# A fused LayerNorm, attention and MLP block on 8 cores: longer DMA runs, down-weight sums taken from the weight ring by VectorE, and a reordered start

### What does this kernel compute?

```python
# x: (32, 2048, 1024) f32, drawn from a normal distribution
# w_qkv (1536, 1024) f32, w_out (1024, 512) f32, b_out (1024,) f32
# w_gate, w_up (3072, 1024) int32, w_down (1024, 3072) int32, all in -127..127
xn = layernorm(x)                          # no scale or shift, eps 1e-5
q, k, v = split(xn @ w_qkv.T)              # 512 wide each, one head
attn = softmax(causal(q @ k.T * 512**-0.5))
a = (attn @ v) @ w_out.T + b_out
f = (silu(xn @ (w_gate/127).T) * (xn @ (w_up/127).T)) @ (w_down/127).T
out = x + a + f
```

### What does the change do?

What it does:

- DRAM tensors x_t and out are laid out as the tiles are used, so that each partition moves one run of 8 KB instead of four of 2 KB; the host permutes them. scr_gu and scr_dn are written in runs as long as the sums are.
- The gate/up quarters are cast into the tile that is stored, beside their sums, so one tile leaves in two DMAs (before: three, the raw quarters apart).
- Plain down unit n now holds all of the output chunk n, both its halves. For units 0, 1 and 2 VectorE makes the five sums from the weights that lie in the ring (add_dn), and the raw quarters are stored from the ring too; a slot is loaded anew only when they are stored. Only the fourth chunk is loaded again and added by GpSimd, one sum to a unit, in units 21 to 25.
- The residual for the second half of sequence 0 is loaded in unit 28 instead of 31. Tiles 0 to 7 of the next sequence's rows are normalised in pairs in the plain units, the first six transposed by TensorE instead of by DMA. The plain units use 6 PSUM banks instead of 8.
- In sequence 0, VectorE only makes the first guess of the reciprocal deviation; GpSimd refines it, in between issuing loads and making gate/up sums. Rows 4 to 10 are fetched as earlier tiles are normalised.
- The bf16 copy of the QKV weights is stored behind gate/up stores 10, 11 and 12 instead of at the start.

The diff, cut to its core:

```diff
-LN_UNIT_0 = {13: 0, 15: 1, 20: 2, 21: 3, 23: 4, 24: 5, 26: 6, 27: 7, 29: 8, 31: 9, 33: 10, 35: 11}
+LN_UNIT_0 = {32: 8, 33: 9, 34: 10, 35: 11}
...
-PLAIN_BANKS = (4, 5, 6, 7, 2, 3, 0, 1)
+PLAIN_BANKS = (4, 5, 2, 3, 6, 7)
...
+ROWS_PE = 6
...
-DN_PREP = {15: (0, 1), 21: (2, 3), 22: (4,), 23: (5, 6), 24: (7,), 25: (8, 9), 26: (10,), 27: (11, 12), 28: (13,), 29: (14, 15)}
-DN_CAST = {14: (0, 1), 19: (2, 3), 20: (4, 5), 22: (6, 7), 23: (8,), 24: (9, 10), 25: (11,), 26: (12, 13), 27: (14,), 28: (15,)}
...
+FROM_RING = (0, 1, 2)
+DN_PREP = {21: ((3, 0),), 22: ((3, 1),), 23: ((3, 2),), 24: ((3, 3),), 25: ((3, 4),)}
...
-GROUPS = ((0, 2), (2, 5), (5, 9), (9, 13), (13, 16))
+GROUPS = ((0, 2), (2, 4), (4, 9), (9, 13), (13, 16))
...
+FIRST_ROWS = {0: (4, 5), 1: (6,), 2: (7, 8), 3: (9, 10)}
...
+def ln_pair(s, u):
+    return (2 * (u - NQ), 2 * (u - NQ) + 1) if plain(s, u) else ()
...
     if s == 0:
-        o += [("B", 0), ("B", 1), ("G", 0), ("L", 0), ("L", 1), ("T", 0), ("B", 2), ("B", 3), ("B", 4), ("G", 1)]
-        o += [("L", 2), ("T", 1), ("L", 3), ("T", 2), ("L", 4), ("T", 3)]
+        o += [("B", 0), ("B", 1), ("G", 0), ("B", 2), ("B", 3), ("G", 1), ("L", 0), ("L", 1), ("T", 0)]
+        o += [("L", 2), ("T", 1), ("L", 3), ("T", 2), ("T", 3)]
...
     if s == 0:
-        o += [("B", 5), ("B", 6), ("B", 7), ("B", 8), ("G", 2), ("L", 5), ("T", 4)]
+        o += [("B", 4), ("B", 5), ("B", 6), ("B", 7), ("B", 8), ("G", 2), ("L", 4), ("T", 4), ("L", 5)]
...
-    x_t = nc.dram_tensor("x_t", [NSEQ, D, T], F32, kind="ExternalInput").ap()
+    x_t = nc.dram_tensor("x_t", [NSEQ, 2, 4, 128, 2048], F32, kind="ExternalInput").ap()
...
-    out = nc.dram_tensor("out", [NSEQ, D, T], F32, kind="ExternalOutput").ap()
+    out = nc.dram_tensor("out", [NSEQ, 2, 4, 128, 2048], F32, kind="ExternalOutput").ap()
...
-        def raw_gu(idx):
+        def stage_gu(idx):
             r = idx % 3
             if idx >= GU_FIRST:
-                return accb[:, r * 4608: r * 4608 + 2048]
-            return tmpb[:, 4096 + r * 2048: 4096 + (r + 1) * 2048] if r < 2 else xs[:, 7680: 9728]
-        def sum_gu(idx):
+                return accb[:, r * 4608: r * 4608 + 3584]
+            return xs[:, r * 3584:(r + 1) * 3584] if r < 2 else tmpb[:, 4096: 7680]
+        def rest_gu(idx):
             r = idx % 3
             if idx >= GU_FIRST:
...
-        def raw_dn(n):
-            return accb[:, (n % 4) * 4096: (n % 4) * 4096 + 1792]
-        def sum_dn(n):
-            return accb[:, (n % 4) * 4096 + 1792: (n % 4) * 4096 + 4032]
-        def plain_w(n, q2):
-            w0 = slot_of(0, NQ + n) * 7168 + q2 * 3584
+                return accb[:, r * 4608 + 3584:(r + 1) * 4608]
+            return xs[:, 7168 + r * 1024: 7168 + (r + 1) * 1024]
+        def plain_w(n, r):
+            w0 = slot_of(0, NQ + n) * 7168 + r * 3584
...
+        def quarters_dn(o):
+            if o in FROM_RING:
+                return [plain_w(o, k // 2)[:, (k % 2) * 1792:(k % 2 + 1) * 1792] for k in range(4)]
+            return [accb[:, k * 1792:(k + 1) * 1792] for k in range(4)]
+        def sum_dn(o, k):
+            if o in FROM_RING:
+                n = (5 * FROM_RING.index(o) + k) % 4
+                return tmpb[:, n * 2048: n * 2048 + 1792]
+            return accb[:, 7168 + k * 1792: 7168 + (k + 1) * 1792]
+        def sem_dn(o, k):
+            return f"DS{(5 * FROM_RING.index(o) + k) % 4 if o in FROM_RING else k % 4}"
+        def add_dn(e, o, k):
+            a11, a12, a22, a21 = quarters_dn(o)
+            a, b, op = ((a11, a12, ALU.add), (a21, a22, ALU.add), (a11, a22, ALU.add), (a21, a11, ALU.subtract), (a12, a22, ALU.subtract))[k]
+            e.tensor_tensor(sum_dn(o, k), a, b, op).then_inc(*ev("dr" if o in FROM_RING else "dp", o, k))
...
+        def ring_stored(e, o):
+            e.wait_ge(*at("dr", o, 4))
+            for n in range(2):
+                e.wait_ge(*at(f"DR{n}", o))
...
             def store(s, hf, C):
                 if s == 0 and hf == 0:
-                    q.wait_ge(*at("add", 0, 0, 2 * (C // 2) + 1, 1, C % 2))
+                    q.wait_ge(*at("add", 0, 0, 3, C // 2, C % 2))
                 else:
                     q.wait_ge(*at("add", s, hf, LAST[C], 3))
-                q.dma_start(out=out_part(out, s, C, hf),
-                            in_=acc[:, C * 2048:(C + 1) * 2048].rearrange("p (q t) -> p q t", t=512)).then_inc(*ev(f"OS{C}", s, hf, by=16))
...
 
             def gu_store(idx):
                 j, mat = divmod(idx, 2)
-                to = scr_gu[j].rearrange("p (k m c) -> p k m c", m=2, c=512)[:, :, mat, :]
                 q.wait_ge(*at("gp", idx))
-                q.dma_start(out=to[:, 0:5:2, :], in_=sum_gu(idx)[:, 0:1536].rearrange("p (k c) -> p k c", c=512)).then_inc(*ev(f"GS{idx % 3}", idx, 0, by=16))
-                q.dma_start(out=to[:, 5:7, :], in_=sum_gu(idx)[:, 1536:2560].rearrange("p (k c) -> p k c", c=512)).then_inc(*ev(f"GS{idx % 3}", idx, by=16))
-                q.dma_start(out=to[:, 1:4:2, :], in_=raw_gu(idx)[:, 0:1024].rearrange("p (k c) -> p k c", c=512)).then_inc(*ev(f"GR{idx % 3}", idx, by=16))
-            def dn_store(n):
-                o, part = divmod(n, 4)
-                col = o * 1792 + part * 448
-                q.wait_ge(*at("dp", n))
-                q.dma_start(out=scr_dn[0:5].rearrange("m p c -> p m c")[:, :, col: col + 448],
-                            in_=sum_dn(n).rearrange("p (m c) -> p m c", c=448)).then_inc(*ev(f"DS{n % 4}", n, by=16))
-                q.dma_start(out=scr_dn[5:7].rearrange("m p c -> p m c")[:, :, col: col + 448],
-                            in_=raw_dn(n)[:, 0:896].rearrange("p (m c) -> p m c", c=448)).then_inc(*ev(f"DR{n % 4}", n, by=16))
+                q.dma_start(out=scr_gu[j][:, mat * 2048:(mat + 1) * 2048], in_=stage_gu(idx)[:, 0:2048]).then_inc(*ev(f"GS{idx % 3}", idx, 0, by=16))
+                q.dma_start(out=scr_gu[j][:, 4096 + mat * 1536: 4096 + (mat + 1) * 1536], in_=stage_gu(idx)[:, 2048:3584]).then_inc(*ev(f"GS{idx % 3}", idx, by=16))
+            def dn_store_raw(o):
+                for n, k in ((0, 0), (1, 2)):
+                    if o in FROM_RING:
+                        q.wait_ge(*at(f"N{'AB'[n]}{slot_of(0, NQ + o)}", o))
+                    else:
+                        q.wait_ge(*at("RD0", o))
+                    q.dma_start(out=scr_dn[5 + n][:, o * 1792:(o + 1) * 1792], in_=quarters_dn(o)[k]).then_inc(*ev(f"DR{n}", o, by=16))
+            def dn_store(o, k):
+                q.wait_ge(*at("dr" if o in FROM_RING else "dp", o, k))
+                q.dma_start(out=scr_dn[k][:, o * 1792:(o + 1) * 1792], in_=sum_dn(o, k)).then_inc(*ev(sem_dn(o, k), o, k, by=16))
...
 
             for s in range(NSEQ):
                 if s == 0:
-                    for p in (0, 2, 1):
-                        q.wait_ge(*at(f"WQ{p}", 0))
-                        q.dma_start(out=scr_qkv[p], in_=h[:, 6144 + p * 4096: 6144 + (p + 1) * 4096]).then_inc(*ev(f"WS{p}", by=16))
                     for idx in range(GU_FIRST):
                         gu_store(idx)
+                        if idx in (10, 11, 12):
+                            p = (0, 2, 1)[idx - 10]
+                            q.wait_ge(*at(f"WQ{p}", 0))
+                            q.dma_start(out=scr_qkv[p], in_=h[:, 6144 + p * 4096: 6144 + (p + 1) * 4096]).then_inc(*ev(f"WS{p}", by=16))
                         if idx == GU_FIRST - 4:
                             weights(0, 0, 0)
...
+                    if plain(s, u) and u - NQ in FROM_RING:
+                        dn_store_raw(u - NQ)
+                        for k in range(5):
+                            dn_store(u - NQ, k)
...
+                    if past2 is not None and past2[0] == s:
+                        for ti in ln_pair(*past2):
+                            if not by_pe(s + 1, ti):
+                                xn_T(s + 1, ti)
...
-                        for C in ((C11, C12) if s > 0 else (C21, C22)):
+                        for C in ((C11, C12) if s > 0 else range(4)):
                             store(s, 0, C)
-                    for n in stored:
-                        dn_store(n)
+                    if s == 0:
+                        for o, k in DN_PREP.get(past[1], ()) if past is not None else ():
+                            if k == 0:
+                                dn_store_raw(o)
+                            dn_store(o, k)
...
             def cast_gu(idx):
                 if idx >= 3:
-                    g.wait_ge(*at(f"GR{idx % 3}", idx - 3))
+                    g.wait_ge(*at(f"GS{idx % 3}", idx - 3))
                     g.wait_ge(*at("gp", idx - 3))
-                g.dma_start(out=raw_gu(idx), in_=w_gu[idx]).then_inc(*ev(f"RW{idx % 3}", idx, by=16))
...
+            def five(idx):
+                to = [stage_gu(idx)[:, k * 512:(k + 1) * 512] for k in range(7)]
+                a22, a11, a21, a12 = to[1], to[3], rest_gu(idx)[:, 0:512], rest_gu(idx)[:, 512:1024]
```

(237 more changed lines are left out.)

155 lines of the change are left out of this document (63 added, 92 removed).

### Where does the old version spend its time?

The page is one execution under the profiler, slowest core; times in us unless marked ns, Lnnn a source line. Parts: engine busy times, 40 slices in busy tenths (PEclk is TensorE's granted clock), DMA queues, the critical chain, the costliest instruction groups (busy, mean ns, idle before and its releaser), DMA issues.

```text
span 2622.7 us, 36461 instructions; the slowest of 8 cores (2595.3 to 2622.7 us)
## 1 busy us (share of the span) xinstructions
PE 2473.4 (94%) x11641; PEld 1128.2 (43%) x11641; DVE 1471.0 (56%) x1779; ACT 773.2 (29%) x1158; POOL 688.9 (26%) x1215
## 2 busy tenths in 40 slices
PE   4798989977789999999999999999999999999999
PEld 2354434433334444444444444444444444444444
DVE  4635652355354357766673446766773436676675
ACT  2443231233314323214512423313521432401320
POOL 2761531377321011222331102222330201200110
PEclk9899999988989999999999999999999999999999
DMA  9886777799963365468564356468655455446644
GB/s 226 197 194 159 215 213 149 197 235 230 284 201 83 78 156 210 169 218 277 186 216 129 70 142 217 171 188 274 211 184 192 77 123 202 156 164 202 216 155 162
DMA packets 278904, 480.50 MB, mean 183 GB/s; under 512 B 147520, under 2 KB 193600, under 8 KB 264512
## 3 DMA queue, kind: packets, MB, share of 16 engines
q1 hardware_dynamic: 232512, 371.21, 47.5%
q10 hardware_dynamic: 27408, 76.55, 8.9%
q0 software_dynamic: 18800, 30.41, 8.0%
...
## 4 chain that ended last, share of the span: by engine, by line
PE 82%; DMA 6%; issue 3%; DVE 3%; POOL 2%; ACT 1%; ACTq 1%; SPq 1%; DVEq 0%; POOLq 0%
PE psP L737 21%; PE psS L737 15%; PE psP L836 11%; PE psS L836 11%; PE psP L693 8%; PE psS L658 4%; PE psP L700 4%; PE psP L669 3%; PE psP L863 2%; PE psS L863 2%; DMA scr_dn<-acc 1%; DMA acc<-w_dn 1%; DMA acc<-x_t 1%; PE psS L669 1%; DVE tmp L1007 1%
## 5 line engine op out<-in xcount | busy, mean ns | idle before, releaser
L1007 DVE SCALAR_TENSOR_TENSOR tmp<-psP,tmp 128x1024 f32<-128x1024 f32 x288 | 352.7, 1225 | 348.4 <-PE psP L737 301.7
L737 PE MATMUL psS<-xs,wr 128*128 128x512 bf16 x2304 | 528.6, 379 | 5.4 <-ACT h L1181 5.4
L737 PE MATMUL psP<-xn,wr 128*128 128x512 bf16 x1536 | 370.1, 385 | 38.2 <-DVE h L1031 32.0
L607 POOL TENSOR_TENSOR h<-tmp,sil 128x512 bf16<-128x512 f32 x96 | 111.1, 1158 | 1042.2 <-ACT sil L1216 1029.4
L1007 DVE SCALAR_TENSOR_TENSOR tmp<-psS,tmp 128x1024 f32<-128x1024 f32 x288 | 350.5, 1217 | 44.5 <-PE psS L737 42.8
L737 PE MATMUL psP<-xs,wr 128*128 128x512 bf16 x1536 | 367.5, 383 | 1.7 <-DVE xs L895 1.7
L737 PEld LDWEIGHTS psS<-xs,wr 128*128 128x128 bf16 x2304 | 225.2, 98 | 277.9 <-issue 6.8
L737 PEld LDWEIGHTS psP<-xn,wr 128*128 128x128 bf16 x1536 | 150.7, 99 | 225.4 <-issue 50.2
L737 PEld LDWEIGHTS psP<-xs,wr 128*128 128x128 bf16 x1536 | 151.4, 99 | 188.6 <-issue 12.8
L693 PE MATMUL psP<-xn,h 128*128 128x512 bf16 x1024 | 229.2, 383 | 2.4 <-ACT xn L1164 2.4
L836 PE MATMUL psP<-h,wr 128*128 128x512 bf16 x840 | 203.0, 385 | 24.2 <-DVE av L1051 13.3
...
## 6 DMA issues: line engine op xcount, KB each, us to landing
...
```

What stands on the lines that cost most here:

```text
L607: g.tensor_tensor(hpart(0, j), t3[:, 512:1024], sil[:, 0:512], ALU.mult).then_inc(*ev("hp", s, hf, j, C11))
L737: m = t.matmul(ps[:, mat * 512:(mat + 1) * 512], wr[:, w0: w0 + 128], mov, start=(start and dc == 0), stop=(dc == 3), skip_group_check=not ...
L1007: v.scalar_tensor_tensor(dst, ps, sign * DEQ, other, ALU.mult, op).then_inc(*ev("chain", s, hf, j, key))
```

### How fast was the old version?

| what | value |
|---|---|
| time, median of 3 runs (lowest, highest) | 2819.46 us (2613.85, 3013.39) |
| time of the profiled execution | 2624.21 us |
| its span: slowest core (core 1), fastest core | 2622.7 us, 2595.3 us |
| mean granted TensorE clock, all cores | 0.979 to 0.987 |
| PE busy, DVE busy, ACT busy, POOL busy (core 1) | 94%, 56%, 29%, 26% |
| DMA moved, mean rate | 480.50 MB, 183 GB/s |
| DMA packets: all, under 512 B, under 2 KB | 278904, 147520, 193600 |
| PE busy of 918.0 us up to 918 us | 788.68 us |

### What was predicted before the run?

TensorE was taken to bound the kernel nearly everywhere except in the first sequence. From 2614 us, 50 off in the middle and 7 in the opening gave about 2557 us, 8 times in 10 between 2525 and 2600.

### Did it help?

The edit saved 1.2% of the run time.

The changed kernel takes 0.988 of the time before (95% interval 0.985 to 0.991): 2576.73 and 2588.9 us against 2613.85 and 2620.17 us. I had forecast 2557 us from 2614, a ratio of 0.978, and given the better odds to a gain of over 2%; the measured interval lies wholly within 2%. (Executions in which the cores of a die got a lowered clock are left out where whole times are compared; they put the medians of all runs at 2768.28 and 2719.82 us.) The profiled execution took 2588.9 us; its cores span 2556.9 to 2587.4 us, against 2595.3 to 2622.7 before. The median of the eight cores fell by 40.7 us, the slowest core by 35.3.

The account below looks back on a forecast made before the run.

Parts of the forecast that it names:

- TensorE loses 66 us in the middle of sequence 0, and 50 come back: Four stretches of sequence 0, 262 us long: about 66 us lost to idle time and lowered clock, 50 expected back.
- The lost time is the small rounds': Same stretches: sixteen small rounds load, add and store down weights, GpSimd 47 to 49 us of 65 busy.
- The sums fit into the plain units at little cost: Plain down units: VectorE, busy 13.5 us of 66, takes 15 sums; six row transposes cost TensorE some 4 us.
- The residual comes three units earlier, which removes a wait of 13.3 us: Down products after the four stretches: wait 13.3 us for VectorE, which awaits the residual's tile; it comes some three units earlier.
- Long runs shorten transfers: Stores and the residual's loads get shorter through long runs, no separate size given; later sequences gain nothing.
- The opening gains 7 us net: Opening attention: 7 us net from freeing VectorE, though GpSimd holds back QKV weight loads and gate sums while refining.
- Moving the refinement frees VectorE: Opening attention: TensorE's transposes wait 17.2 us behind VectorE's queue; moving the refinement away frees VectorE.

### Why the forecast of the middle held on the median core and that of the opening did not

The change took the kernel to 0.988 of its time (0.985 to 0.991), about 32 us, where 57 us (0.978) were forecast. The main cause of the gain is that GpSimd's queue no longer holds VectorE, and TensorE behind it, in the quad units of sequence 0's second half: these units fell from 200.6 to 163.4 us (in them, TensorE's waits behind VectorE fell from 29.6 to 7.7 us, and its wait ahead of the first down product from 9.9 to nothing), and the down units behind them from 103.4 to 93.7. Two things left those units together, GpSimd's small rounds of load, add and store for the down weights, and the normalising of seven row tiles of the next sequence, whose variances GpSimd also computes; no run parts them. On the median core the main cause of the shortfall is the opening, where the forecast had a gain of 7 us and the trace has a loss of 9.4.

1. *TensorE loses 66 us in the middle of sequence 0, and 50 come back.* Nearly right on the median core, and partly by luck, since part of it came in ways that the forecast hadn't counted (2 and 4 below). From the beginning of the plain down units to sequence 1, where the forecast put it, 44.7 us came back. Another 4.8 us came in the first half's quad units, of which the forecast said nothing and whose cause is open; together they are the 49.5 us by which the traces differ between the first quad unit's second product and sequence 1. With the opening put back and the rest kept, the kernel ran at 0.980 of the time before (0.975 to 0.985). On the slowest cores, core 1 before and core 3 after, the same part fell by 34.7 us only, from 567.1 to 532.4.

2. *The lost time is the small rounds'.* In part shown. With four of a round's five sums left out of the kernel before, the quad units still took 190 us: some 11 of the 37 us are the adding. GpSimd works its queue off in order, and a good part of what it had saved in adding it then stood waiting for loads and stores to land (41.1 us for 19.7 on one core), with the DMA share still at 1.10. What the forecast overlooked is who stood behind GpSimd: VectorE waited 33.9 us in seven places for the variances of row tiles (34.4 with one sum), TensorE behind it. The change moved these tiles away as well, so whether the other 26 us are the rounds or the rows is open. On one core the DMA share went from 1.11 to 0.76 and the granted clock from 0.89 to 0.97. The clock is part of the gain: 674 products took 158.4 us of busy time at 0.89 and 149.2 at 0.97.

3. *The sums fit into the plain units at little cost.* Right: 99.3 us became 101.5 us with 15 sums on VectorE, six row transposes on TensorE and all the stores, at a DMA share up from 0.67 to 0.82 over that stretch. The whole stretch grew by less than the 4 us put down for the transposes alone.

4. *The residual comes three units earlier, which removes a wait of 13.3 us.* The wait went, the reason was wrong. With the load put back to its late place the down units took 94.7 us, with the early load 93.7. In the kernel before, the residual wasn't held by the rounds' stores either: on core 1 the last of these landed at 683.6 us and the load was issued at 685.9, right behind ScalarE's last silu. But its four tiles then took 14.5 to 29.7 us to land, the last at 717.4; VectorE waited 15.2 us for ScalarE to add the bias to them, and then 13.6 us, to 723.5, for the variance of a row tile, which waited for ScalarE, whose queue was held by the same tiles. With the load as late as that in the changed kernel, the median of the first landing is 7.1 us for 14.8 and of the last 20.8 for 30.0. Long runs, fewer transfers beside them and the moved rows can each have done this, and no run parts them. Here I took one link of a chain of waits for its cause.

5. *Long runs shorten transfers.* They do (the residual's 1 MB lands in 12.4 us for 16.5, and there are 219258 packets for 278904), and it isn't seen in the time: in the three later sequences, where no order of work changed, 1829.4 us became 1828.8. TensorE is busy there for 1810 of 1830 us in both.

6. *The opening gains 7 us net.* **This is the step that failed: it lost 9.4 us.** I priced the 17.2 us that TensorE's transposes waited behind VectorE as something to be won, and the load on GpSimd as something small against it. That wait was read on one core. On four of the eight cores it was 0 to 3 us, and they waited 11 to 13 us further on instead, for the second product of the first quad unit: that product needs the memory that the gate sums pass through, so in both kernels the opening of most cores ends when the 18th gate sum is stored. Before, the last sum ended at 207 us and the product began at 214.3; the first product had begun at 204.0. The change put more into the chain of sums, and it ended at 218 us and the product began at 223.7. Most of this is the doing of three stores: with nothing but those of the QKV copy back at the start, the last sum ended at 210 us and the product began at 216.1, that is 7.6 us of the 9.4 (5.9 against a kernel that differs from the changed one only in a later load of the residual, on the same chip). With these 3 MB in the middle of the attention, GpSimd waits 15.6 us for the gate weights to land, with them at the start 8.9 (medians of the cores, 130 to 225 us). At the start they delayed nothing: the first score product came at 62.2 us, for 63.5.

7. *Moving the refinement frees VectorE.* It does. In the trace of before, an operation of VectorE on three numbers a partition took 6.13 us, and another one 5.97 us, while the same kind takes 0.16 to 0.17 us when GpSimd is idle (core 1, VectorE first, then GpSimd; the lines left out are further adds of its two rows of five):

```profile
112.30 6.13 DVE L904 TENSOR_SCALAR st<-mv 128x3 f32<-128x3 f32 x1
118.54 0.17 DVE L906 TENSOR_SCALAR st<-st 128x3 int32<-128x3 int32 x1
...
121.83 5.97 DVE L917 SCALAR_TENSOR_TENSOR st<-mv,st 128x3 f32<-128x3 f32 x1
```

```profile
112.22 0.57 POOL L477 DMA_DIRECT2D xs<-w_gu  x1
112.81 1.17 POOL L493 TENSOR_TENSOR xs<-tmp 128x512 bf16<-128x512 bf16 x1
...
117.26 1.14 POOL L498 TENSOR_TENSOR xs<-tmp 128x512 bf16<-128x512 bf16 x1
121.62 0.57 POOL L477 DMA_DIRECT2D tmp<-w_gu  x1 [3.22 <-DMA scr_gu<-tmp]
...
126.64 1.14 POOL L498 TENSOR_TENSOR xs<-xs 128x512 bf16<-128x512 bf16 x1
```

   The adds in a row end at 118.4 and 127.8 us, and so do VectorE's two operations. The Trainium skill states this in "SBUF — State Buffer", section "Who interferes with whom": VectorE and GpSimd share a pair of ports as an exclusive lock, and the one that comes second is blocked, not slowed. This trace agrees, and adds that a blocked operation may sit out a whole row of adds, five of them here, not one; both operations began while GpSimd issued the load just ahead of the row. With the refinement put back on VectorE in the changed kernel the first quad unit's second product began at 231.7 us and the plain units at 388.2, 6.9 later than in the changed kernel; there the attention ended last and not the gate sums (203 us). So beside the other changes of the opening the move paid. Against the kernel before no gain shows: with the QKV copy's stores back at the start and the refinement on GpSimd the second product began at 216.1 us, in the kernel before at 214.3, and the gate sums end that stage in both. The first score's delay (63.5 us for 54.9) cost little, then: with those stores at the start it was still at 62.2.

The metric adds one thing. It is the slowest of eight cores, and in the changed kernel's profiled execution one core's quad units waited 17.1 us for their weights and took 174.9 us where the median took 163.4. That core set the span: 35.3 us less than before, where the medians differ by 40.7. Between the two slowest cores the shortfall lies elsewhere than on the median: their second product began at 225.4 us before, on the core with the 17.2 us wait, and at 224.4 after, 1 us won where 7 were forecast, and the middle gave back 34.7 us where 50 were forecast.

The remainder in those quad units is 163.4 us against 145 for 12 units at the 12.1 us that one takes at full clock. A part of it is again GpSimd's queue: it waits for the fourth chunk of down weights to land (35.7 us on core 3, 21.7 on core 1) with the MLP's products behind it, then VectorE waits 8.0 and 9.4 us for such a product and TensorE 5.8 and 7.2 us for VectorE. Open are how the 26 us divide between rounds and rows, the 4.8 us in the first half's quad units, and how the 8.6 us at the first score divide: putting the groups back gave 2.4 of them.
